# Unsplit F32 products in four layers of a three-part forward pass, and a new order of chunks, low parts and TensorE's branch

### What does this kernel compute?

```
x = layernorm(x + L0_attn(x))      # attention over channels, heads of 8
x = layernorm(x + L0_ffn(x))       # r = sigmoid(W_r xr), k = relu(W_k xk)^2, out = r * (k @ W_v)
x = layernorm(x + L1_attn(x)):
    lifted  = tanh(relu(x @ Wl1 + bl1) @ Wl2 + bl2)
    x_trans = relu(concat(x, lifted) @ Wf1 + bf1) @ Wf2 + bf2
    Bm, Cm  = x_trans @ W2 + b2, x_trans @ W3 + b3            # 16 states
    delta   = softplus(x_trans @ W1 + b1)
    h_new   = exp(-celu(delta * A)) * h_init + x_trans * delta * Bm
    out     = sum over the 16 states of Cm * h_new
x = layernorm(x + L1_ffn(x)):      # ternary weights times 8
    h = silu(x @ w1 * s1) * (x @ w2 * s2)                     # 128 -> 512
    h = gelu(h @ h1 * sh1);  h = gelu(h @ h2 * sh2)           # 512 -> 512
    out = h @ w3 * s3                                         # 512 -> 128
```

### What does the change do?

- `value`, `layer2`, the second half of `fusion` and `transformed` are made as one F32 matmul each from the unsplit activations and weights, in place of `mm3`. Their sixteen splits on VectorE go.
- The four chunks no longer go through the layers together: chunks 0 and 1 run ahead, and chunks 2 and 3 follow behind them, partly inside the scan. The orders of TensorE, ScalarE and VectorE are written out anew for this, and the buffers, PSUM banks and the order of `vbuf` change to fit.
- GpSimd makes six low parts of the weights (blocks 5 to 10), at the time when ScalarE has made their high parts; VectorE makes five. The magnitudes are taken in four pieces in place of nine.
- GpSimd's halves of `state_v` are those of groups 1, 2, 3, 5, 6, 9, 10, 11 and 13 (nine as before); it adds the halves of 14 groups in place of 11. Its `direct` steps move into the loop.
- The flag is made before the scan, and TensorE reads it and branches before the scan; the scan stands in both branches. In the second half of the scan every sum is issued two groups late.
- `x3(0)` stands ahead of the last `state_p`, the first two of `y3_log` and the first `y3_rstd` ahead of the last `state_da`, three tiles of the first gated stage ahead of the last three sums, and ScalarE's table for Silu is loaded ahead of the MLP.

```diff
         amax = sb("amax", [P, NS])
         nfill = 3 + 2 * KH
         NFILL = (nfill + 3) // 4
-        LOW_SPANS = ((0, 1), (1, 2), (2, 4), (4, 5), (5, 6), (6, 7), (7, 8), (8, 9), (9, 11))
+        LOW_SPANS = ((0, 4), (4, 6), (6, 8), (8, 11))
         NLOW = len(LOW_SPANS)
...
-            return e % 4 != 0 and 2 < e < NE - 1 and j == 1
...
         NE = NG * NCH // 2
-        POOL_ADDS = tuple(e for e in range(NE - 1) if e % 2 == 0 or e > NG)
+        POOL_ADDS = tuple(e for e in range(NE - 1) if e % 2 == 0 or e > 2)
...
+            for f in range(DVE_LOWS, nfill):
+                pool.wait_ge(fill_hi, max(1, f - 2 * FILL + 2))
+                g.tensor_tensor(wf[:, f, 1, :], wf_raw[:, f, :], full(wf[:, f, 0, :]),
+                                ALU.subtract).then_inc(fill_lo_pool, 1)
+            pool.wait_ge(fill_lo_pool, nfill - DVE_LOWS)
...
+            c_parts(0)
+            c_parts(1)
+            c_parts(2)
+            pool.wait_ge(a_ok, 2)
             z_product(0)
-            late_at = {1: (10,)}
-            r = 0
-            for e in range(NE):
+            v_sum(0)
+            z_product(1)
+            v_sum(1)
+            pool.wait_ge(e_vp, 2)
+            c_parts(3)
+            r = 2
+            for e in range(NE - 1):
                 if r < len(on_pool) and on_pool[r][0] == e + 2:
-                    h, j, n = on_pool[r]
-                    pool.wait_ge(e_zp, r + 1)
-                    pool.wait_ge(e_t, GN * h + j + 1)
-                    g.tensor_tensor(vbuf[h % NB][:, j, :], vbuf[h % NB][:, j, :], zmax, ALU.add).then_inc(e_vp, 1)
+                    z_product(r)
+                    v_sum(r)
                     r += 1
-                    if r < len(on_pool):
-                        z_product(r)
                 if e in POOL_ADDS:
                     pool.wait_ge(e_p, e + 1)
                     b = vbuf[e % NB]
                     g.tensor_tensor(b[:, 0, :], b[:, 0, :], b[:, 1, :], ALU.add).then_inc(e_add, 1)
-                for f in late_at.get(e, ()):
-                    late_fill_low(f)
+                if 1 <= e <= 2:
+                    direct(2 * e - 2)
+                    direct(2 * e - 1)
...
+            act.preload_act_table(ACT.Tanh)
+            feed_forward(0)
+            low_magnitude(0)
+            fill_high(2 * FILL, 2 * FILL + 1)
+            feed_forward(1)
+            low_magnitude(1)
+            fill_high(2 * FILL + 1, 2 * FILL + 2)
+            feed_forward(2)
+            fill_high(2 * FILL + 2, 2 * FILL + 3)
+            feed_forward(3)
+            act.preload_act_table_set(LN_EXP)
+            square(y2_mm, y2_sq, 0)
+            square(y2_mm, y2_sq, 1)
+            rstd_of(y2_var, y2_ln, y2_rs, 0)
+            square(y2_mm, y2_sq, 2)
+            rstd_of(y2_var, y2_ln, y2_rs, 1)
+            square(y2_mm, y2_sq, 3)
+            rstd_of(y2_var, y2_ln, y2_rs, 2)
+            layer1(0)
+            rstd_of(y2_var, y2_ln, y2_rs, 3)
+            layer1(1)
+            act.preload_act_table(ACT.Tanh)
+            layer2(0)
+            layer2(1)
+            low_magnitude(2)
+            fusion(0)
+            layer1(2)
+            fusion(1)
+            layer1(3)
+            transformed(0)
+            state_weights(11, 13)
+            layer2(2)
+            transformed(1)
+            state_weights(13, NS)
+            layer2(3)
+            fusion(2)
+            act.preload_act_table_set(LN_EXP)
...
+            log_exp(0)
+            transformed(2)
             c_copy(0)
-            log_part(0)
+            low_magnitude(3)
+            log_exp(1)
+            fusion(3)
+            log_ln(0)
+            log_ln(1)
             c_copy(1)
-            log_part(1)
+            transformed(3)
+            c_copy(2)
             act.wait_ge(a_ok, 2)
             state_t(0)
-            c_copy(2, 2)
-            log_part(2, 2)
             state_t(1)
+            c_copy(3)
+            state_t(2)
             state_da(0)
-            state_t(2)
+            log_exp(2, 2)
+            state_t(3)
+            log_ln(2, 2)
             state_da(1)
-            state_t(3)
             for e in range(2, NE):
...
                     state_t(e + 2)
+                if e == NE - 1:
+                    y3_log(0)
+                    y3_log(1)
+                    y3_rstd(0)
...
-            y3_log(0)
-            y3_log(1)
-            low_magnitude(NLOW - 1)
-            y3_rstd(0)
             y3_rstd(1)
...
+            act.preload_act_table(ACT.Silu)
...
-            def split_k2(c):
-                split(k2_ok, k2_hi, k2_lo, bs3, lambda c: parts(tr, c), c)
-            fill_low(5)
-            split_k2(0)
-            fill_low(6)
-            for c in range(1, NCH):
-                split_k2(c)
-                if c < NCH - 1:
-                    fill_low(6 + c)
-                gate(c - 1)
-            fill_low(9)
-            gate(NCH - 1)
...
-            for c in range(NCH):
-                split(l1_ok, l1_hi, l1_lo, bs1, lambda c: parts(tr, c), c)
-            for c in range(NCH):
-                split(l2_ok, l2_hi, l2_lo, bs3, lambda c: parts(lr, c), c)
-            for c in range(NCH):
-                split(f1_ok, f1_hi, f1_lo, bs1, lambda c: parts(tr, c), c)
-            for c in range(NCH):
...
+            gate(0)
+            gate(1)
+            gate(2)
+            gate(3)
+            second_input(0)
+            second_input(1)
+            second_input(2)
+            second_input(3)
...
+            split_transformed(0)
             bounded(0)
+            split_transformed(1)
             bounded(1)
             c_times_b(0)
+            split_transformed(2)
+            weighted(0)
             step_size(0)
-            bounded(2)
+            step_size(1)
             c_times_b(1)
-            step_size(1)
-            bounded(3)
-            weighted(0)
-            weighted(1)
+            split_transformed(3)
+            c_times_b(2)
+            dve.wait_ge(low_mm, 1)
+            v.tensor_reduce(low_any[:, :], ps[:, FLAG_BANK, 0:NLOW], AX.X, ALU.add).then_inc(low_flag, 1)
             dve.wait_ge(a_ok, 2)
             dve.wait_ge(d_ps, 2)
             state_v(0)
-            c_times_b(2)
+            weighted(1)
+            weighted(2)
+            bounded(2)
             c_times_b(3)
+            bounded(3)
+            state_v(1)
+            weighted(3)
+            state_v(2)
+            state_p(0)
+            state_v(3)
             step_size(2)
             step_size(3)
-            weighted(2)
-            weighted(3)
-            state_v(1)
-            state_p(0)
-            state_v(2)
             state_p(1)
-            state_v(3)
...
+                if e == NE - 1:
+                    x3(0)
...
-            dve.wait_ge(low_mm, 1)
-            v.tensor_reduce(low_any[:, :], ps[:, FLAG_BANK, 0:NLOW], AX.X, ALU.add).then_inc(low_flag, 1)
-            x3(0)
...
             def value(c):
-                wait_split(pe, k2_lo, c)
-                mm3(ps[:, c, :], pair(w0, 4), parts(tr, c)).then_inc(v_mm, 1)
+                pe.wait_ge(k2_ok, c + 1)
+                m.matmul(ps[:, c, :], w0f[:, 4, :], bs3[:, cs(c)], start=True, stop=True).then_inc(v_mm, 1)
...
+            def layer2(c):
+                pe.wait_ge(l1_ok, c + 1)
+                m.matmul(ps[:, c, :], w1raw[:, 1, :], bs1[:, cs(c)], start=True, stop=True).then_inc(l2_mm, 1)
...
+            def fusion(c):
+                pe.wait_ge(l2_ok, c + 1)
+                m.matmul(ps[:, 4 + c, :], w1raw[:, 3, :], bs3[:, cs(c)], start=False, stop=True).then_inc(f1_mm, 1)
...
+                pe.wait_ge(f1_ok, c + 1)
+                m.matmul(ps[:, c, :], w1raw[:, 4, :], bs1[:, cs(c)], start=True, stop=True).then_inc(xt_mm, 1)
+            def step_input(c):
...
-                pe.wait_ge(y3_sq, c + 1)
-                if c < 2:
-                    pe.wait_ge(e_v, v_by_dve(NE - 1))
-                else:
-                    pe.wait_ge(y3_cp, c + 1)
-                m.matmul(ps[:, VAR_BANK[c], :], ones[:, :], bdl[:, cs(c)], start=True, stop=True).then_inc(y3_var, 1)
-            def delta_copy(c):
-                pe.wait_ge(d_ok, c + 1)
-                if c >= 2:
-                    pe.wait_ge(e_v, v_by_dve(NG - 1))
-                m.matmul(ps[:, 6 + c % 2, :], ident[:, :], bdl[:, cs(c)], start=True, stop=True).then_inc(d_ps, 1)
+            fusion_input(0)
+            layer1(1)
+            layer2(0)
+            fusion_input(1)
+            layer2(1)
+            layer1(2)
+            fusion(0)
+            layer1(3)
+            fusion(1)
+            transformed(0)
+            layer2(2)
+            transformed(1)
+            layer2(3)
+            fusion_input(2)
+            fusion(2)
+            step_input(0)
+            c_and_b(0)
+            transformed(2)
+            fusion_input(3)
+            step_input(1)
+            c_and_b(1)
+            fusion(3)
             b_times_c(0)
+            transformed(3)
+            c_and_b(2)
```

(33 more changed lines are left out.)

289 lines of the change are left out of this document (134 added, 155 removed).

### What does the profiler show before the change?

The page is one execution under the profiler, slowest core; times in us unless marked ns, Lnnn a source line. Parts: engine busy times, 40 slices in busy tenths (PEclk is TensorE's granted clock), DMA queues, the critical chain, the costliest instruction groups (busy, mean ns, idle before and its releaser), DMA issues.

```text
span 272.0 us, 2799 instructions
## 1 busy us (share of the span) xinstructions
PE 237.6 (87%) x893; PEld 160.2 (59%) x893; DVE 225.2 (83%) x374; ACT 187.9 (69%) x267; POOL 117.8 (43%) x94
## 2 busy tenths in 40 slices
PE   6869899997998567999989993989999989999970
PEld 6868568544863133455544551657888867888850
DVE  4997798999999899987999959096099999798465
ACT  4488899899967989997989770366954544463330
POOL 3500000000025967699999970067034558155210
PEclk9997999999999555999997998699999999999996
DMA  5940000000000000000000000000000000020002
GB/s 160 385 181 1 1 0 2 0 0 0 0 0 2 0 0 1 0 2 0 0 0 2 0 0 5 0 2 0 0 0 2 1 0 0 4 77 0 0 0 77
DMA packets 4848, 6.17 MB, mean 23 GB/s; under 512 B 384, under 2 KB 2656, under 8 KB 4832
## 3 DMA queue, kind: packets, MB, share of 16 engines
q1 hardware_dynamic: 4832, 5.97, 6.4%
HBM read 4.92 MB, written 1.05 MB: 22 GB/s over the span
## 4 chain that ended last, share of the span: by engine, by line
DVE 43%; PE 38%; ACT 9%; issue 6%; DMA 2%; SPq 0%; DVEq 0%; ACTq 0%
PE ps L1209 8%; PE ps L1270 7%; PE ps L1271 7%; PE ps L1185 3%; DVE xr L987 2%; DVE bs L972 2%; DVE bx L902 2%; DVE bx L894 2%; DVE tr L990 2%; DVE bx L908 2%; PE ps L216 2%; DVE bs L894 2%; DMA bx<-in_x_dram 2%; PE ps L218 2%; PE ps L217 2%
## 5 line engine op out<-in xcount | busy, mean ns | idle before, releaser
L678 ACT ACTIVATE bs<-ps,vec 128x512 f32<-128x512 f32 x48 | 31.4, 692 | 30.8 <-PE ps L1271 27.2
L1185 PE MATMUL ps<-tr,h0sel 96*128 96x512 f32 x64 | 26.3, 530 | 6.5 <-DVE bx L902 3.7
L381 POOL CAST tr<-bs 96x512 fp32r<-96x512 f32 x4 | 2.9, 733 | 67.0 <-ACT bs L593 66.9
L443 POOL TENSOR_TENSOR xr<-bs,xr 128x512 fp32r<-128x512 f32 x12 | 16.1, 1348 | 24.9 <-DVE xr L987 24.9
L1270 PE MATMUL ps<-xr,wf 128*128 128x512 f32 x64 | 25.4, 396 | 0.0
L1271 PE MATMUL ps<-xr,wf 128*128 128x512 f32 x64 | 25.3, 396 | 0.0
L1185 PEld LDWEIGHTS ps<-tr,h0sel 96*128 96x128 f32 x64 | 12.9, 216 | 20.1 <-issue 7.7
L1209 PE MATMUL ps<-bx,centre 128*128 128x512 f32 x32 | 20.0, 771 | 4.4 <-issue 4.4
L443 POOL TENSOR_TENSOR tr<-bs,tr 128x512 fp32r<-128x512 f32 x8 | 10.9, 1360 | 22.5 <-DVE tr L987 22.5
L987 DVE CAST tr<-bs 128x512 fp32r<-128x512 f32 x16 | 7.4, 489 | 12.6 <-ACT bs L678 12.6
L972 DVE SCALAR_TENSOR_TENSOR bs<-ps,vec,bs 128x512 f32<-128x512 f32 x16 | 11.5, 741 | 7.1 <-ACT bs L678 7.0
(11 more groups left out here) (237 smaller groups left out, 728.7 us busy)
## 6 DMA issues: line engine op xcount, KB each, us to landing
wf_raw<-in_w_mlp_dram SPq DMA_DIRECT2D x2, 1024.0 KB, 8.7
bx<-in_x_dram SPq DMA_DIRECT2D x4, 256.0 KB, 5.6
out_dram<-bdl SPq DMA_DIRECT2D x4, 256.0 KB, 2.3
wf_raw<-in_w_mlp_dram SPq DMA_DIRECT2D x1, 768.0 KB, 11.1
bdl<-in_w_ssm_dram SPq DMA_DIRECT2D x1, 448.0 KB, 8.1
wa<-in_w_attn_dram SPq DMA_DIRECT2D x1, 256.0 KB, 2.6
w0raw<-in_w_ffn_dram SPq DMA_DIRECT2D x1, 192.0 KB, 7.6
h0T<-in_state_dram SPq DMA_DIRECT2D x1, 48.0 KB, 5.6
```

Source lines behind the costliest of these rows:

```text
L443: g.tensor_tensor(sl[:, 1, o, :], hbuf[k][:, o, :], full(sl[:, 0, o, :]), ALU.subtract).then_inc(m_lo_p, 1)
L678: a.activation(hbuf[k][:, o, :], ring(mbank(i, stage, k, o)), ACT.Gelu if stage else ACT.Silu, scale=vec[:, s + o:s + o + 1]).then_inc(m_a ...
L1185: last = m.matmul(ps[:, 2 * j + k, :], h0sel[:, group_states(e)[j], :], tr[0:96, 0, cs(2 * (e // NG) + k)], start=True, stop=True)
```

### What were the times without the change?

| what | us |
|---|---|
| median of 3 runs | 272.38 (272.16 to 273.73) |
| the profiled execution, as timed | 273.77 |
| its span, first to last instruction | 272.0 |
| PE, DVE, ACT, POOL busy | 237.6, 225.2, 187.9, 117.8 |
| mean granted TensorE clock | 0.928 |

### Faster or slower?

The edit saved 1.0% of the run time.

The changed kernel takes 269.89 us (median of 8 runs, 269.22 to 272.36) against 272.98 us before (median of 8): a ratio of 0.9897, 95% interval 0.9858 to 0.9936. The gain is real and small, 2.8 us by the ratio, about half of the 5.8 us forecast. The profiled execution took 269.86 us, its span is 268.0 us.

A forecast was written before the change was run, and what follows sets the result against it. It took VectorE's splits to bound the layers, no engine to have room in the scan, and a branch stop behind. Gains 2.8 + 7.4 = 10.2, less 4.4 for collisions, give 5.8 us: 268.0 profiled, median 266.6, range 260 to 272.5.

The forecast's parts named there:

- The layers: Stage ahead of the scan: new orders laid out by hand start the scan's loop 5.5 us earlier, without collisions.
- (a): Front, about 31 to 36 us: GpSimd's low parts delay VectorE's, 0.9 us in hand; 2.4 us lost (0 to 3.0).
- (b): Layers: c_parts of chunks 0 to 2 beside two splits on VectorE's path; 1.0 us lost (0 to 2.0).
- these stops go. What is late next is GpSimd: Scan: VectorE's old stops (6.3 us) vanish, GpSimd's halves come late; 2.8 of 5.5 us left at its end.
- (c): Scan's end: x3(0) on VectorE beside GpSimd's additions of groups 13 and 14; 1.0 us lost (0 to 2.0).
- the cheap sums of groups 3, 5 and 7: Scan: three four-matmul sums made cheap give TensorE 5.2 us back, so VectorE's old stops go.
- From scan to MLP: Last product to first hidden layer: 13.2 us instead of 20.6, a gain of 7.4, 4.16 of it the branch's stop.
- No collisions: Rival: GpSimd's collisions with VectorE don't bite, gain 10.2, 262.2 us (260 if late halves cost less); chance 0.22.
- GpSimd bounds the scan: Rival: GpSimd's 54.6 us and full collisions leave the scan's end unmoved; gain 2 to 3, 270 us; chance 0.13.
- The low clock: Rival: TensorE's gaps in the scan halve its clock, 1.35 us lost per such group; 277 to 281 us; chance 0.10.
- The late start: Rival: hops in the layers underrated by 4 us, so the scan starts no earlier; gain 1.8, 270.6 us; chance 0.10.
- 10.2 less 7.0: Whole kernel: gain without collisions, less the upper bounds of all three collision terms, by the skill's rule in full.

The follow-up runs named there:

- a1: Changed kernel, but GpSimd begins its six low parts only behind the four splits of x1: 266.65 us, ratio 0.9765 to the kernel before.
- a6: Changed kernel with the 16 splits and mm3 back in the four layers, in the new order of chunks: 277.99 us, ratio 1.0196.
- b1: Kernel before with the four unsplit F32 products alone, their 16 splits gone, old order kept: 273.05 us, ratio 1.0008.
- e3: Changed kernel with d1's three edits, and GpSimd's additions of groups 5 and 7 taken out too: 262.14 us, ratio 0.9596.
- a2: Changed kernel, but TensorE sums the two halves of group 3 itself, without GpSimd's addition: 267.63 us, ratio 0.9798.
- b2: Kernel before without reading the flag and without the branch, going straight to the MLP without low parts: 266.67 us, ratio 0.9752.
- e1: d1 with the flag read and the branch taken behind the scan's loop, the flag still made early: 265.18 us, ratio 0.9713.
- d1: Changed kernel with low parts behind x1's splits, group 3 added by TensorE, x3(0) behind the last state_p: 262.88 us, ratio 0.9639.
- a4: Changed kernel, but x3(0) stands behind the last product, TensorE's tiles and sums ordered to match: 268.72 us, ratio 0.9849.
- e2: d1, with TensorE repeating one half of ch two more times for group 7 and three for group 10: 262.36 us, ratio 0.9609.

### Why was the prediction off?

**The sum by parts.** The forecast for the profiled execution was 268.0; it took 269.86, 1.9 more. In the median it is 3.3, because the forecast took over that the profiled execution lay 1.39 us above its median, and that of the changed kernel lies on it. That offset was chance, not a property of the kernel (the second trace of the changed kernel lies 0.95 below its median). In the trace the layers came 1.0 us earlier than forecast, the scan took 3.4 more, and from scan to MLP it took 0.6 less.

**The layers: right.** `state_v(4)` was put at 100.5 plus 2.4 for (a) and 1.0 for (b), 103.9; it came at 102.88 (104.09 in the second trace). The layer stage gives what the layout by hand said. (a) was sized 2.4 and delays `rk(0)` by 2.31 (a1), which is near, but by other terms: the low parts lost 2.17 as bounded, `amin`, with one small SBUF input, lost 1.07 that no row had warned of, and the 0.9 in hand took some of it back. (b) shows as a split of 0.98 instead of 0.69 at 84.84 and two casts of 0.95 and 0.58 instead of 0.43 at 79.69 and 84.22, together 0.96 of VectorE's time for a term of 1.0; what of it reached the scan wasn't tried. F32 products and order were taken together, and a6 and b1 show why they have to be.

**The scan: this is the step that failed**, "these stops go. What is late next is GpSimd", with 2.8 of 5.5 us left at its end. From `state_v(4)` to the last product the forecast has 61.6 us and 1.0 for (c), 62.6; the trace has 66.0. Of these 3.4 us, 1.0 is `x3(0)`: (c) was sized 1.0 and took 2.02 in the trace, all in its cast, since the prediction looked only at operations with two inputs. The other 2.4 are stops: 58.9 us of before, 4.2 more of work and 6.3 less of stops leave 4.8 for new stops in the forecast, and there were 7.21. The stop ahead of group 6 was forecast at 3.6 and is 3.52, with the chain that was named. What was missing are 1.00 (ScalarE), 1.46 (the dip of the clock) and 1.23 (`y3_variance` in TensorE's queue ahead of group 14's `ch`). The forecast's stops hold TensorE's clock at 1.00, and this is the term that failed: in the second trace, without two of the three dips, the stops come to 5.13 us and the scan to 63.7, 1.1 us over the forecast, of which 1.0 is (c). Behind this stands a wrong account of cause: the prediction credited the cheap sums of groups 3, 5 and 7 with 5.2 us of TensorE and so with the end of the old stops. With all three dear again (e3, one trace) no stop of 2 us comes back, and the kernel is about 3.4 us faster. (In a2, with group 3's alone, a stop of 2.83 us stands in a dip of the clock and not at an old place.) What took the old stops away wasn't tried by itself and stays open. The new order of the sums, two groups behind, is a candidate for the stops of the second half alone: in the first half the sums stand one group behind in both kernels.

**From scan to MLP: right in size.** 13.2 us were forecast, it took 12.6; b2 confirms the stop and the half clock as one cost of 6.8 us. The list that the 13.2 is said to add up from (6.9, six and a half tiles at 0.93, 1.7) comes to 14.6: it counts four sums, and group 12's ran at 163.43, ahead of the last product's end. The mechanism was half right: by e1 an early flag does most of it (4.8 us), the place of the branch 2.0. Queued behind the branch at 96.6 to 98.55 TensorE stood for 1.96 us and VectorE didn't notice, as said.

**The rivals.** *No collisions* failed as a forecast: (a) and (c) are there. That d1 took 262.88 against its 262.2 doesn't confirm it, since d1 also leaves out an addition worth 2.25 us; a kernel without the collisions alone wasn't run, and by the medians of a1 and a4 it would stand at an estimated 265.5. *GpSimd bounds the scan* came near in time (270) with half of its mechanism: the late half and the (c) collision are there, and GpSimd's additions are what the scan could do without. *The low clock* was real and smaller than it needed: three dips, worth about 2 us against the trace with one, not five groups of 1.35 us. *The late start* didn't happen. The Trainium skill, "GPSIMD Engine Reference", section "Key points", taken in full, would have given 10.2 less 7.0, that is a gain of 3.2; measured were 2.8. That its number was nearer is luck: the losses of VectorE that the traces show in the three places are 3.24, 0.96 and 2.02, 6.2 in all, the 0.9 in hand took part of that back, and the dips of the clock, worth about 2 us, are no part of it. Two operations with one SBUF input were held as well (0.43 to 2.45 us, 0.17 to 1.24 us); whether they ran in the 2-port mode that the page names besides the two inputs, no trace here shows.

### What carries over to other kernels?

When work moves to GpSimd, list every VectorE operation that lies beside it, casts and tiny ones as well, and count the whole overlap where they stand on the path; a later start of the GpSimd work got back 2 to 4 us for one line. Price an edit together with the one that makes it matter: the F32 products were worth 0 in the old order and 8.1 us in the new one, and the branch 6.8 us, 2.0 or nothing that can be measured, depending on what else was late. Compute a flag early even where the branch can't move, so that the read can begin while the engine still has products to run. And look at the granted clock of more than one trace before a stop is put down to an order of work: two traces of one kernel differed by 2.3 us in the scan.

### What did the runs show of the hardware?

A VectorE cast of 128x512 that takes 0.43 us took 2.45 us beside a GpSimd addition of 2.73 us, and a minimum with a constant on 128x16 took 1.24 us instead of 0.17 beside GpSimd's low parts: the cast ends 0.28 us behind the addition, and the minimum 0.03 us behind the first low part (30.30 to 31.83), so such operations wait for most of the GpSimd instruction rather than share with it. Its twin, issued as that low part ended, took 0.16. GpSimd pays little for it (2.73 us instead of 2.39). Reading a value and branching on TensorE stopped it for 4.16 us right behind the instruction that made the value, for 1.96 and 1.58 us where the value was old; in all three a packet of the instruction queue moves 2.45 to 2.63 us ahead of the next matmul. And idle times of TensorE of 1.75, 2.10 and 2.78 us were followed by a granted clock of 0.50 for 3 to 7 us in one trace of the changed kernel, while in the other 1.73 and 2.23 us at the same places left it at 1.00; where it fell, VectorE stopped for 1.46 us, behind a sum at half speed. In e2 one idle time was filled with repeated products, and the clock kept 1.00.
